# Earlier loads of the mixing matrices, on the other DMA queue

**Trace summary.** How to read it: one execution, slowest core, us unless ns; L and a number is a source line. 1 busy time by engine, 2 the same in 40 slices (tenths; PEclk the granted TensorE clock), 3 DMA queues, 4 the chain that set the end, 5 groups by cost and what they waited for, 6 DMA issues and landing times. The chain is left out here.

```text
span 4406.6 us, 147307 instructions
## 1 busy us (share of the span) xinstructions
PE 3596.1 (82%) x60425; PEld 2677.6 (61%) x60425; DVE 2759.3 (63%) x9374; ACT 2495.0 (57%) x4718; POOL 447.6 (10%) x646
## 2 busy tenths in 40 slices
PE   3899989989989989989854133999999799979856
PEld 2667767767767767767643112777777577756632
DVE  4447667666666766666754523777777577767621
ACT  3456666675676676665521112777777577756621
POOL 2001001001001001001001100111111111111100
PEclk7679999999999999999965566999999899989965
DMA  5000000000000000000013477223333423344459
GB/s 197 15 8 25 13 24 24 17 19 24 17 19 24 22 14 24 24 12 24 11 64 58 98 177 184 63 68 81 68 76 77 89 72 74 75 89 81 85 158 268
DMA packets 258759, 282.17 MB, mean 64 GB/s; under 512 B 129917, under 2 KB 196109, under 8 KB 252229
## 3 DMA queue, kind: packets, MB, share of 16 engines
q1 hardware_dynamic: 258193, 275.01, 24.8%
q0 software_dynamic: 32, 0.00, 0.0%
HBM read 155.85 MB, written 119.11 MB: 62 GB/s over the span
## 5 line engine op out<-in xcount | busy, mean ns | idle before, releaser
L1753 DVE COPY cm_W<-cm_ring 128x512 f32<-128x512 f32 x1472 | 956.4, 693 | 289.7 <-PE cm_ring L1622 276.2
L1712 ACT COPY cm_W<-cm_ring 128x512 f32<-128x512 f32 x1472 | 933.6, 700 | 324.7 <-PE cm_ring L1622 323.3
L1642 PE MATMUL cm_Zp<-cm_W,cm_X 128*16 128x128 f32 x23552 | 816.7, 276 | 32.1 <-issue 31.4
L1642 PEld LDWEIGHTS cm_Zp<-cm_W,cm_X 128*16 128x16 f32 x23552 | 583.0, 97 | 131.9 <-issue 49.6
L603 PE MATMUL st_psF<-k_w2T,st_h 128*128 128x128 f32 x4096 | 612.0, 298 | 4.3 <-DVE st_y L857 4.3
L603 PEld LDWEIGHTS st_psF<-k_w2T,st_h 128*128 128x128 f32 x4096 | 528.4, 203 | 78.3 <-issue 65.6
L1622 PE MATMUL cm_ring<-cm_V,cm_M 54*128 54x128 f16 x11776 | 511.8, 220 | 59.9 <-DMA cm_M<-mrows 42.8
L1622 PEld LDWEIGHTS cm_ring<-cm_V,cm_M 54*128 54x128 f16 x11776 | 347.6, 95 | 252.8 <-issue 204.4
L789 DVE CUSTOM_DVE_ANT_0 st_Sm<-st_psS,k_mask 128x196 f32<-128x196 f32 x1024 | 308.5, 357 | 283.0 <-issue 89.6
L688 ACT COPY st_PT<-st_psT 98x512 f32<-98x512 f32 x512 | 298.5, 583 | 317.8 <-PE st_psT L538 316.7
L538 PE MATMUL st_psT<-k_ident,st_Pr 128*98 128x128 f32 x2048 | 360.8, 304 | 79.9 <-ACT st_PT L688 63.6
(11 more groups left out here) (299 smaller groups left out, 4300.3 us busy)
## 6 DMA issues: line engine op xcount, KB each, us to landing
cm_Y<-y_bins SPq DMA_DIRECT2D x46, 512.0 KB, 3.9
zd<-cm_Zs SPq DMA_DIRECT2D x184, 128.0 KB, 4.0
cm_Zt<-zd SPq DMA_DIRECT2D x46, 512.0 KB, 3.5
yinv<-cm_Yi SPq DMA_DIRECT2D x46, 512.0 KB, 3.0
st_strip<-xn_pad SPq DMA_DIRECT2D x32, 490.0 KB, 3.6
cm_M<-mrows SPq DMA_DIRECT2D x48, 288.0 KB
y_bins<-fw_y SPq DMA_DIRECT2D x32, 384.0 KB
iv_y<-yinv SPq DMA_DIRECT2D x16, 768.0 KB
```

Source lines behind the costliest of these rows:

```text
L1642: mm = pe.matmul(Zp[32 * j:32 * j + 16, s // 4, P * (s % 4):P * (s % 4) + P], X[unit % 2][:, n, r, 1 - w:3 - w].rearrange("d v s b -> d (v ...
L1712: act.copy(w_part(r, 2 * k + n, 1), ring[n][:, 1, :].rearrange("d (s c) -> d c s", c=2 * BINS))\
L1753: v.tensor_copy(w_part(r, 2 * k + n, 0), ring[n][:, 0, :].rearrange("d (s c) -> d c s", c=2 * BINS))\
```

**Starting point.**

| what | value |
|---|---|
| median of 3 runs | 4410.47 us (4394.91 to 4418.34) |
| the profiled execution, own time | 4408.4 us |
| its span in the profile | 4406.6 us |
| TensorE busy over the span | 3596.1 us (82%) |
| DMA issues of `u` | from 2557.0 us |
| first matmul of the forward transform | 2598.7 us |
| first instruction of `channel_mix` | 2708.3 us |
| first input transform on TensorE | 2714.1 us, 3.75 us long |
| its copies, and the GpSimd work on X behind them | 2717.9 to 2723.0 us |
| first W job, last pair of the first half begun | 2733.4 us, 2744.0 us |
| TensorE waits for M, whole stage | 42.8 us in 5 waits |
| TensorE waits for Zt, whole stage | 49.2 us in 8 waits |

**Task.**

```python
def _stu_conv(phi, u, n):
    Vf = jnp.fft.rfft(phi, n=n, axis=0)
    Uf_p = jnp.fft.rfft(u, n=n, axis=1)
    ...
    U_plus = jnp.fft.irfft(Vf[None, :, :, None] * Uf_p[:, :, None, :], n=n, axis=1)[:, :sl]
    ...
def _compute_spectral(u, sigma, phi, Mpp, Mpm):
    s = sigma ** SIGMA_POW
    out = jnp.einsum('btkd,k,kde->bte', U_plus, s, Mpp)
    return out + jnp.einsum('btkd,k,kde->bte', U_minus, s, Mpm)
...
for i, frac in enumerate((1, 2, 4, 8)):
    si = _stu(x[:, :T // frac], sigma, phi, M_u[i], M_phi_plus[i], M_phi_minus[i])
    outs.append(jnp.pad(si, ...))
return jnp.sum(jnp.stack(outs, axis=-1) * weights, axis=-1)
```

**Patch.** V and both halves of M move to SBUF tiles that exist from `spectral_prepare` on (M shares its space with a buffer of that stage). The loads for unit 0 are issued by ScalarE at the start of `spectral_forward`. At a range change ScalarE issues the 6 DMAs of an M half right behind its last copy of that half. The first input transform comes after the first half's 16 W jobs (eight on each of the two tiles).

```diff
-def spectral_forward(nc, f1, u_dram, y):
+def spectral_forward(nc, f1, u_dram, y, M, m_in, V, v_in, mrows, vrows):
...
         @block.scalar
         def _(act):
             m = GROUPS[0][1] - GROUPS[0][0]
+            load_v(act, V, v_in, vrows, 0)
+            for r in range(2):
+                load_m(act, M, m_in, mrows, 0, r)
             for t in range(H):
                 act.wait_ge(y_done, 2 * t + 1)
...
+def load_m(eng, M, m_in, mrows, n, r):
+
+    for h in range(2):
+        for at, part in enumerate((0, 1, 0)):
+            eng.dma_start(M[r][64 * h + KA * at:64 * h + KA * at + KA],
+                          mrows[n, r, part].rearrange("k (e h) d -> h k e d", h=2)[h]).then_inc(m_in[r], 16)
...
-        place(1, ("in", 0))
         for unit in range(NUNIT + 1):
             for r in range(2):
...
+                if unit == 0 and r == 0:
+                    place(1, ("in", 0))
...
             load_y(0)
-            load_v(0)
-            load_m(0, 0)
-            load_m(0, 1)
             sp.wait_ge(filled[1], count(1, ("in", 0)))
             load_y(1)
             for unit in range(NUNIT + 1):
                 if unit < NUNIT:
                     if unit:
                         formed(unit - 1, 1)
-                    if unit and first[unit]:
-                        load_m(UNIT_RANGE[unit], 1)
                     if unit + 1 < NUNIT:
-                        load_v(unit + 1)
+                        load_v(sp, V, v_in, vrows, unit + 1)
                     if unit and unit + 1 < NUNIT:
                         sp.wait_ge(filled[1], count(1, ("in", unit)))
                         load_y(unit + 1)
-                    if unit + 1 < NUNIT and first[unit + 1]:
-                        formed(unit, 0)
-                        load_m(UNIT_RANGE[unit + 1], 0)
...
-            pe.wait_ge(table_in, 48)
-            inputs(0)
             for unit in range(NUNIT + 1):
                 for r in range(2):
...
+                    if unit == 0 and r == 0:
+                        pe.wait_ge(table_in, 48)
+                        inputs(0)
...
             def weights(unit, r, k):
                 for n in range(2):
                     act.wait_ge(filled[n], count(n, ("form", unit, r, 2 * k + n)))
                     act.copy(w_part(r, 2 * k + n, 1), ...).then_inc(by_act[n], 1)
+                if k == NJOB // 2 - 1 and unit + 1 < NUNIT and first[unit + 1]:
+                    load_m(act, M, m_in, mrows, UNIT_RANGE[unit + 1], r)
```

More of the change, by code:

```diff
@@ L1097, in spectral_prepare @@
 def spectral_prepare(nc, ident, f1, f1_dram, g2_dram, phi, sigma, m_u, m_plus, m_minus, log_weights, gumbel, yv, vrows,
-                     mrows, mgain):
+                     mrows, mgain, pp):
     with ExitStack() as ctx:
@@ L1120, in spectral_prepare @@
         zs = sb("zs", [P, 4])
-        pp = [sb(f"pp{n}", [P, 2, KF, P]) for n in range(2)]
         mu = [sb(f"mu{n}", [P, LAGS, P]) for n in range(2)]
@@ L1461, in _, with load_v, channel_mix @@
                                     1.0 / (F_SCALE * U_SCALE), None, ALU.mult).then_inc(y_dve, 1)
-def channel_mix(nc, g2_dram, gi_dram, y, vrows, mrows, mgain, zd, yinv):
+def load_m(eng, M, m_in, mrows, n, r):
[3 more added lines that the diff above has]
+                          mrows[n, r, part].rearrange("k (e h) d -> h k e d", h=2)[h]).then_inc(m_in[r], 16)
+def load_v(eng, V, v_in, vrows, unit):
+    for h in range(2):
+        eng.dma_start(V[unit % 2][64 * h:64 * h + KROW],
+                      vrows[:, :, 2 * BINS * unit:2 * BINS * unit + 2 * BINS].rearrange("r k c -> k r c"))\
+            .then_inc(v_in[unit % 2], 16)
+def channel_mix(nc, M, m_in, V, v_in, g2_dram, gi_dram, y, vrows, mrows, mgain, zd, yinv):
     with ExitStack() as ctx:
@@ L1478, in channel_mix @@
         W = [sb(f"W{r}", [P, 2 * BINS, P]) for r in range(2)]
-        M = [sb(f"M{r}", [P, P // 2, P], F16) for r in range(2)]
-        V = [sb(f"V{n}", [P, 2, 2 * BINS], F16) for n in range(2)]
         X = [sb(f"X{n}", [P, BINS, 2, 3, 2, B]) for n in range(2)]
@@ L1488, in channel_mix @@
         by_dve, by_act = [sem("by_dve0"), sem("by_dve1")], [sem("by_act0"), sem("by_act1")]
-        v_in, y_in, m_in = [sem("v_in0"), sem("v_in1")], sem("y_in"), [sem("m_in0"), sem("m_in1")]
+        y_in = sem("y_in")
         table_in, x_ready, zp_clear, zp_ready = sem("table_in"), sem("x_ready"), sem("zp_clear"), sem("zp_ready")
@@ L1527, in load_y @@
                     .then_inc(y_in, 16)
[L1529 to L1539, removed]
             def formed(unit, r):
@@ L1586, in inputs @@
                 pe.wait_ge(y_in, 16 * (unit + 1))
-                if unit:
-                    pe.wait_ge(by_dve[1], count(1, ("in", unit)) - 1)
-                    pe.wait_ge(by_act[1], count(1, ("in", unit)) - 1)
+                pe.wait_ge(by_dve[1], count(1, ("in", unit)) - 1)
+                pe.wait_ge(by_act[1], count(1, ("in", unit)) - 1)
                 for f in range(2):
@@ L1677, in each_job @@
                 extra(unit)
+            elif unit == 0:
+                extra(-1)
         def w_part(r, i, h):
@@ L1703, in extra @@
             def extra(unit):
-                if unit:
+                if unit > 0:
                     bins_out(unit - 1)
@@ L1722, in spectrum @@
                             .then_inc(z_act, 1)
-            bins_in(0)
             for unit in range(NUNIT + 1):
@@ L1919, in program @@
                 strips(nc, pers, tok, xn_pad, x, u_dram, t_dram)
-        with ExitStack() as inner:
+        with ExitStack() as mixed:
+            rows = [mixed.enter_context(nc.sbuf_tensor(f"k_M{r}", [P, 2 * KF * P], F32)) for r in range(2)]
+            M = [t[:].bitcast(F16).rearrange("p (e d) -> p e d", d=P) for t in rows]
+            pp = [t[:].rearrange("p (s k e) -> p s k e", s=2, k=KF) for t in rows]
+            V = [mixed.enter_context(nc.sbuf_tensor(f"k_V{n}", [P, 2, 2 * BINS], F16)) for n in range(2)]
+            m_in, v_in = ([mixed.enter_context(nc.semaphore(f"k_{s}_in{n}")) for n in range(2)] for s in "mv")
+            inner = mixed.enter_context(ExitStack())
             f1 = inner.enter_context(nc.sbuf_tensor("k_f1", [P, TAU // 2, 2, 2 * NFA], F16))
             spectral_prepare(nc, ident, f1, f1_dram, g2_dram, phi, sigma, m_u, m_plus, m_minus, log_weights, gumbel, yv,
-                             vrows, mrows, mgain)
-            spectral_forward(nc, f1, u_dram, y)
-        channel_mix(nc, g2_dram, gi_dram, y, vrows, mrows, mgain, zd, yinv)
+                             vrows, mrows, mgain, pp)
+            spectral_forward(nc, f1, u_dram, y, M, m_in, V, v_in, mrows, vrows)
+            inner.close()
+            channel_mix(nc, M, m_in, V, v_in, g2_dram, gi_dram, y, vrows, mrows, mgain, zd, yinv)
         spectral_inverse(nc, ident, f2_dram, yinv, t_dram, out)
```

**Estimate beforehand.** Inside the mix TensorE and the copies behind it set the pace, at its start the load of M. Terms -23 + 20 + 7 = +4 us, no measurable change: 4415 us, range 4378 to 4450.

**After the run.** About level: a run takes 0.47% more time than it did.

The changed kernel takes 4429.56 us (median of 20 runs, 4409.68 to 4452.13) against 4408.8 us (20 runs of the kernel before): ratio 1.0047, 95% interval 1.0033 to 1.006. It is slower by 21 us, a small but clear difference. The profiled execution has a span of 4435.2 us.

What follows compares the result with a forecast made beforehand.

Steps and rivals of the forecast that it cites:

- within 0.5%: Whole kernel: time changes by no more than 0.5% either way, chance 0.50; faster by more 0.22, slower by more 0.28.
- The gain at the mix's start: Mix's start: with M and V loaded, the first half's jobs start at once, applications from about 2731 instead of 2754, -23 us.
- The price of the early load: Forward transform: an estimated 25 us of DMA work for M beside u, little won back behind it, cost about 20 us.
- placed beside u it delays u, or holds ScalarE: Forward transform: M's load delays u or holds ScalarE issuing when the first products are ready, about 20 us.
- The range changes: Three changes in the mix: z is free but issues hold ScalarE, about 25 us each against 22.6 before, 7 us worse.
- fast case: M slips into forward DMA gaps, issuing holds ScalarE much less than SyncE; start's 23 us and half of 68, 4355 us.

**Why the prediction was right, and by which terms it was off.**

The forecast was 4415 us, range 4378 to 4450, with "within 0.5%" as the likeliest case; measured were 4429.56 us, within the range, and a slowdown of 0.47% (0.33 to 0.6%), which is clear of noise and only just within the 0.5%. The forecast's sum was -23 + 20 + 7 = +4 us. The two traces give -21.5 + 28.2 + 14.1 = +20.8 us for the same three terms. So the gain was right, both costs were too small, by 15 us together, and the range, 72 us wide, held the difference. That the medians of the runs differ by 20.8 us too is agreement to the tenth by chance: the two profiled spans differ by 28.6 us.

**The main cause.** Twelve loads of 288 KB in a row, or six at a range change, hold the engine that issues them until its DMA queue has drained most of them, and on ScalarE that time lies on TensorE's path. In the forward stage ScalarE was held for 73.0 us and made its first copy at 2634.0, 30.6 us behind the first product, and the stage grew by 28.2 us. At the first range change it was held for 14.5 and 15.8 us, of which TensorE stood for 12.7 and 11.3 us. Taking the hold off the path shows it for the forward stage: with all its copies on VectorE the early loads cost the stage 8.2 us (161.2 against 153.0) in place of 28.2. At the range changes, one load behind each pair of copies in place of six in a row took the three units from each change on, all three changes together, from 358.3 to 333.0 us and the whole kernel to a ratio of 1.0003 (0.998 to 1.0026).

**The gain at the mix's start: right.** Forecast was that with M and V there the first half's jobs start at once and 23 us go. The output of unit 0 came 21.5 us earlier in the mix (69.5 against 90.9 us), and 21.8 us earlier with the early load and the later input transform alone.

**The price of the early load: the mechanism was half right, the term too small.** I took 25 us of DMA work for M that would be done beside u, and got 20 us. In fact M was hardly moved beside u: 0.23 MB of it in 43 us, 3.03 MB in the 33 us behind. u came only 1.6 us later, and nearly the whole load stood between u and ScalarE's first copy. The step that failed is "placed beside u it delays u, or holds ScalarE": I left both open and priced them alike by the DMA work. The 25 us are three quarters of the 33.8 us for which the same 12 issues had held SyncE, three quarters being the engines' busy share (of the 41 us that the prediction names it would be 31 us). But M's small packets didn't fill the engines: behind u, M had them to itself, kept them busy for 77.1%, and took the whole 33 us, while nothing else was ready to use the rest. The elapsed time and not the busy share is the price when an engine is held for it. That the stores of y would win little back was right: 2.4 us of 30.5. With nobody held the DMA work costs 8 us, most of it beside the stores of y; what remains, 20 us, is ScalarE's hold. Price and gain of the early load together are +4.6 us with the range changes back on SyncE (forward +26.5, first unit -21.8) and +6.7 us in the changed kernel.

The Trainium skill, "DMA: Bandwidth & Descriptors", section "Issuing engines are not separate DMA queues", says that DMAs of all issuing engines run on the same DMA engines, and that issuing from several saves only the time to start a DMA on the sequencer, usually small beside the transfer. The first agrees with the trace: the two queues took 92.5% and 3.7% of one set of 16 engines. The second doesn't carry over: 12 issues took 33.8 us on SyncE, where the last of M released TensorE 41.6 us after the first issue, and 73.0 us on ScalarE.

**The range changes: right in kind, half in size.** I forecast that z (the stores of Zs, the load of Zt) would be free, and that ScalarE's hold would cost 25 us per change (30.9 us of issues less 3 us of lookahead per half), where the queue on SyncE cost 22.6: +7 us for three. An ordinary unit takes 30.7 us (645.3 / 21), three take 92.2; so a change cost 22.5 us before (344.2 / 3 - 92.2) and 27.2 us after (358.3 / 3 - 92.2): +14.1 us in all. With only the loads at the changes moved to ScalarE it was +15.2 us, and the kernel's ratio 1.0024 (0.9999 to 1.005). The hold itself was priced well: ScalarE was held for 30.3 us at the first change and TensorE stood for 24.0 us of them, a lookahead of 6.3 us against my 6. The step mis-sized is the comparison of 25 with 22.6. The 22.6 was read from the length of units and holds everything that a change costs, and the 25 holds the stands alone. Compared alike, TensorE's long waits went from 56.5 us (for Zt and M) to 71.5 us (behind ScalarE) over the three changes, +15.0 us. Around them a change costs another 3 to 4 us in both kernels (22.5 less 18.8, 27.2 less 23.8). What these are, no run separates; the granted clock, 1.00 ahead of the first change, fell as low as 0.50 before and 0.63 after in stretches of 10 us around it.

**Rivals.** That the DMA work itself, whoever issues, costs the 28 us fell with the copies on VectorE. That M's transfers collide with z and Y and set the cost of a change fell with the spaced loads: same transfers, 25 us less. That freeing SyncE would pay at the changes is half true: TensorE's wait for Zt went from 49.2 to 13.8 us over the stage, but ScalarE's hold took more than this gave. The prediction's fast case, 4355 us, lay outside its own range (from 4378); its condition, issues that hold ScalarE much less than SyncE, did not come: 30.3 us at the first change against 30.9.

The whole-kernel ratios (1.0013 with the early load alone, 1.0024 with the loads at the changes alone, intervals of about 0.003 to either side) agree with the sum but couldn't have told it; the split rests on stage lengths, one profile a kernel, where the sum of the three changes lay at 344.2, 344.2 and 346.7 us with the loads on SyncE and at 358.3, 359.4 and 359.6 us with them in a row on ScalarE.

**What to carry to other kernels.**

In these traces the duration beside a DMA issue in the timeline was time in which the issuing engine did nothing else. Before moving a burst of loads with short runs to an engine that also computes, add up those durations (here about 2.9 us a DMA from the third on, while its own transfers drain) and ask who waits for that engine. Compare like with like: waits with waits, or unit lengths with unit lengths. A load hidden behind a larger one on another queue may hardly move until that one is done. Put such bursts on an engine without work in the stage, or spread them, at the rate at which they drain.

**What the runs showed of the hardware that I had not expected.**

- Two queues didn't share by bytes: beside 640 packets of 13 KB on average on SyncE's queue, ScalarE's moved 933 packets of about 256 B, 3.7% of the engines' time against 92.5%. With only those small packets at work the engines were busy for 77% and moved 92 GB/s, and u alone came at 200 to 214 GB/s.
- The room ahead of the issuing engine was about two of these DMAs, by an estimate from the issues: spaced behind pairs of copies, the first two took 0.79 and 0.77 us, the following 2.93, 2.93, 3.05 and 4.54 us. The hold depended on what else was in flight: the same 12 issues took 33.8 us at the mix's start, 73.0 us beside u, and 95.3 us beside u and then the stores of y. Beside u, one single issue, the second, took 35.5 us.
